# A four-layer transformer chain: gelu in place, a fifth place of expert weights, batch 1's rows requested earlier, a new order of the steps

**Trace summary.** The page is one execution under the profiler, slowest core; times in us unless marked ns, Lnnn a source line. Parts: engine busy times, 40 slices in busy tenths (PEclk is TensorE's granted clock), DMA queues, the critical chain, the costliest instruction groups (busy, mean ns, idle before and its releaser), DMA issues.

```text
span 1922.5 us, 37968 instructions
## 1 busy us (share of the span) xinstructions
PE 1614.5 (84%) x13911; PEld 1054.3 (55%) x13911; DVE 1114.0 (58%) x2041; ACT 1190.7 (62%) x2786; POOL 790.1 (41%) x656
## 2 busy tenths in 40 slices
PE   3789767856987999999888998999778997797986
PEld 2222326735565765734665775544556876455563
DVE  5611655154776546666787456755776546575663
ACT  2598754611665898487645886688546872365571
POOL 1563233032544556166226355376116431452540
PEclk8699888965989999899898999899899997689897
DMA  5100004600113441011012540010003540110100
GB/s 163 64 2 1 1 28 128 180 27 13 38 41 115 126 125 41 7 42 26 18 36 85 158 129 24 17 28 24 12 29 104 161 120 10 38 34 19 37 19 12
DMA packets 77466, 109.58 MB, mean 57 GB/s; under 512 B 13935, under 2 KB 38755, under 8 KB 77155
## 3 DMA queue, kind: packets, MB, share of 16 engines
q1 hardware_dynamic: 71587, 98.24, 18.1%
q0 software_dynamic: 4096, 8.40, 1.5%
q10 hardware_dynamic: 1600, 0.52, 0.1%
HBM read 74.40 MB, written 15.93 MB: 47 GB/s over the span
## 4 chain that ended last, share of the span: by engine, by line
PE 49%; DVE 18%; ACT 10%; POOL 9%; issue 8%; SPq 2%; DMA 2%; DVEq 0%; POOLq 0%; ACTq 0%
PE PX L1383 6%; PE PX L968 5%; PE PX L1404 5%; PE PX L1201 3%; PE PX L1214 3%; POOL middle_arena L2489 3%; PE PX L1019 3%; PE PX L1305 2%; PE PX L1328 2%; ACT front_arena L1537 2%; PE PX L1443 2%; PE PX L1317 2%; PE PX L1422 2%; PE PX L1433 2%; POOL front_arena L2457 2%
## 5 line engine op out<-in xcount | busy, mean ns | idle before, releaser
L1537 ACT ACTIVATE front_arena<-PX 128x1024 f32<-128x1024 f32 (+3 forms) x288 | 225.9, 823 | 70.4 <-PE PX L1019 68.5
L2457 POOL TENSOR_TENSOR front_arena<-front_arena,tri 128x256 f32<-128x256 f32 x192 | 155.3, 820 | 206.9 <-ACT front_arena L1537 206.3
L2519 POOL TENSOR_TENSOR back_arena<-back_arena 128x512 f32<-128x512 f32 x96 | 144.9, 1514 | 203.6 <-DVE back_arena L2298 203.1
L1713 ACT ACTIVATE back_arena<-PX,fnm 128x128 f32<-128x128 f32 x384 | 136.0, 375 | 57.9 <-DVE fnm L2306 57.7
L1383 PE MATMUL PX<-wqkv,hT 128*128 128x512 f32 x288 | 161.7, 654 | 7.2 <-ACT hT L1672 6.2
L968 PE MATMUL PX<-front_arena 128*32 128x512 f32 (+3 forms) x1152 | 134.1, 540 | 20.4 <-POOL front_arena L2457 17.7
L2524 POOL TENSOR_TENSOR fy<-fm,minus_half 128x16 f32<-128x16 f32 x48 | 141.2, 2943 | 20.2 <-DVE fm L2324 18.8
L2306 DVE TENSOR_REDUCE fnm<-PX 128x4 f32<-128x512 f32 x96 | 66.3, 690 | 127.0 <-PE PX L1404 125.5
L1404 PE MATMUL PX<-back_arena 64*64 64x128 f32 x1536 | 108.5, 282 | 0.6 <-ACT back_arena L1756 0.6
L1404 PEld LDWEIGHTS PX<-back_arena 64*64 64x64 f32 x1536 | 84.7, 136 | 39.6 <-issue 39.1
L2489 POOL DMA_INDIRECT middle_arena<-y_rows,rows x64 | 64.5, 1007 | 97.9 <-DMA y_rows<-middle_arena 80.1
(11 more groups left out here) (443 smaller groups left out, 4071.4 us busy)
## 6 DMA issues: line engine op xcount, KB each, us to landing
W<-in_W SPq DMA_DIRECT2D x48, 258.0 KB, 3.5
W<-in_W SPq DMA_DIRECT2D x48, 256.0 KB, 3.2
back_arena<-back_arena SPq DMA_DIRECT2D x96, 128.0 KB, 2.4
middle_arena<-in_W SPq DMA_DIRECT2D x44, 258.0 KB, 3.2
middle_arena<-in_W SPq DMA_DIRECT2D x44, 256.0 KB, 2.9
xpos<-x_tables SPq DMA_DIRECT2D x48, 128.0 KB, 2.0
y_rows<-middle_arena SPq DMA_DIRECT2D x20, 256.0 KB, 3.8
middle_arena<-x_rows SPq DMA_DIRECT2D x8, 512.0 KB, 4.5
```

Of the source, the lines that this page charges most:

```text
L1537: act.activation(pb[:, :, 0:n], p[:, :, 0:n], ACT.Exp, scale=INV_SQRT_HD).then_inc(freed(b, "S", half, g, kc, jp), 1)
L1713: ins = act.activation(y.fP[:, h, :], p[:, c:c + 128], ACT.Exp, bias=y.fnm[:, h:h + 1], accum_out=y.fden[:, h:h + 1])
L2457: pool.tensor_tensor(pb, pb, tri[:, :].unsqueeze(1).to_broadcast([128, 2, 128]), ALU.mult).then_inc(of_front(b, "masked"), 1)
L2519: pool.tensor_tensor(y.T1[k % 2][:, hs, :], y.T1[k % 2][:, hs, :], y.T2[:, hs, :], ALU.add).then_inc(of_back(b, "rot"), 1)
```

**Old kernel.**

| | before |
|---|---|
| median time | 1913.15 us (1906.26 to 1914.19, 3 runs) |
| profiled execution | 1924.5 us, span 1922.5 us |
| TensorE matmul busy | 1614.5 us (84%) |
| ScalarE busy | 1190.7 us (62%) |
| VectorE busy | 1114.0 us (58%) |
| GpSimd busy | 790.1 us (41%) |
| mean granted TensorE clock | 0.90 |

**Reference program.**

```python
x = _layernorm(x + _L0_attn_ref(x, ...))   # two attentions, 16 heads of 8: causal, then a window of 32
x = _layernorm(x + _L0_ffn_ref(x, ...))    # 8 experts, 2 for each token, tanh-gelu between
x = _layernorm(x + _L1_attn_ref(x, ...))   # linear attention, a state of 64 x 64
x = _layernorm(x + _L1_ffn_ref(x, ...))    # two layers: local attention (8 heads of 64, window 64)
                                           # and a gated feed forward:
    a, g = jnp.split(h @ w1 + b1, 2, axis=-1)          # 341 + 341 columns
    x = x + (a * jax.nn.gelu(g, approximate=False)) @ w2 + b2
```

**Patch.** RUNS and BANKS are new tables; the steps, and the order of the steps within a stream, are as before. Stream G begins after three steps of F instead of thirteen. Behind the last step of M there stood four steps of B among those of C; now there are 21. GL is gone: ScalarE writes the gelu into its chunk of U once the earlier use of U by w2 has been read, and VectorE multiplies in place. The room of GL in back_arena holds a fifth place for expert weights, used by the middles of batches 1 to 3. The sync engine requests batch 1's rows before the zeroing of x_rows and the second group of weights rather than behind them.

```diff
 RUNS = """
-F13 G2 F2 G1 F2 G2 F3 B1 F3 G1 F2 G1 F2 G1 F2 G2 F6 G1 F6 G1 F5 G1 F1 G1
...
-B1 M4 B3 M1 B1 M1 B1 M3 C1 B1 C5 B1 C12 B1 C69 B1 C124
+F3 G1 F4 G1 F5 G1 F3 G2 F3 B1 G1 F3 G1 F1 G1 F3 G1 F2 G1 F8 G1 F2 G1 F5
...
+B2 M1 B2 M2 B1 M1 B1 M2 B4 M1 B1 M1 B2 M2 B2 M1 B1 M1 B9 M4 B1 M1 B4 M2
+B4 M1 B2 M1 B2 M2 B1 M1 B1 M2 B5 M2 B7 M1 B4 M5 B6 M1 B4 M1 B1 M1 B2 M1
+B2 M2 B1 M1 B1 M1 B2 M1 B1 M1 B1 M1 B1 M1 B2 M1 B1 M1 B1 M1 C6 B2 C2 B2
+C2 B1 C2 B1 C2 B1 C4 B1 C11 B1 C8 B1 C3 B1 C7 B1 C3 B1 C8 B1 C25 B1 C3 B1
+C10 B1 C5 B1 C19 B1 C13 B1 C57 B1 C21
 """
...
-        GL = [carve(ba, [128, 512]) for _ in range(2)]
+        more_w = [carve(ba, [128, ROW])]
...
-        last.GL = [carve(ma, [128, 512]) for _ in range(2)]
...
+        def weight_places(b):
+            return W12 + (more_w if b else [])
+
         def weights_in(b, j):
-            return j % WRING, sum(len(range(j % WRING, SLOTS, WRING)) for q in range(b)) + j // WRING + 1
+            n = len(weight_places(b))
+            return j % n, sum(len(range(j % n, SLOTS, len(weight_places(q)))) for q in range(b) if j % n < len(weight_places(q))) + j // n + 1
...
+                            load_x(1)
                             sp.wait_ge(sg("zeros"), ZEROS)
                             sp.dma_start(x_rows.rearrange("(p t) d -> p t d", t=SLOTS),
                                          main.Nb[:, 0:1, :].to_broadcast([128, SLOTS, 128])).then_inc(sg("x_zero"), 16)
                             for dst, s in second:
                                 sp.dma_start(dst, s).then_inc(sg("weights2"), 16)
-                            yield front_at(b, "toT", 0)
-                            load_x(1)
...
-                        ahead = WRING
+                        ahead = len(weight_places(b))
...
                         p = read(act, b, "fw1g", l, h, c)
-                        k = (2 * (DEPTH * PLACE[b] + l) + h) * len(CH) + c
-                        if k >= 2:
-                            act.wait_ge(of_back(b, "U"), k - 1)
-                        act.activation(y.GL[k % 2][0:m, :], p[0:m, :], ACT.Gelu,
+                        if c == 0:
+                            if h:
+                                read(act, b, "fw2", l, 0)
+                            elif l:
+                                read(act, b, "fw2", l - 1, 1)
+                            elif PLACE[b]:
+                                read(act, b - 1, "fw2", DEPTH - 1, 1)
+                        act.activation(y.U[0:m, c, :], p[0:m, :], ACT.Gelu,
                                        bias=fb1[0:m, l, 1, c:c + 1]).then_inc(freed(b, "fw1g", l, h, c), 1)
...
-                        if c == 0:
-                            if h:
-                                read(dve, b, "fw2", l, 0)
-                            elif l:
-                                read(dve, b, "fw2", l - 1, 1)
-                            elif PLACE[b]:
-                                read(dve, b - 1, "fw2", DEPTH - 1, 1)
                         p = read(dve, b, "fw1a", l, h, c)
                         is_free(dve, b, "fw1g", l, h, c)
-                        k = (2 * (DEPTH * PLACE[b] + l) + h) * len(CH) + c
                         frees(dve.scalar_tensor_tensor(out=y.U[0:m, c, :], in0=p[0:m, :], scalar=fb1[0:m, l, 0, c:c + 1],
-                                                       in1=y.GL[k % 2][0:m, :], op0=ALU.add, op1=ALU.mult), b, "fw1a", l, h, c)
+                                                       in1=y.U[0:m, c, :], op0=ALU.add, op1=ALU.mult), b, "fw1a", l, h, c)
                         signal(theirs(b, "U"))
```

More of the change, by code:

```diff
@@ new lines @@
+G1 F2 G1 F2 G1 F1 G2 F3 G2 F1 G1 F2 G1 F1 G1 F7 G2 F3 G1 F1 G1 F1 G1 F1
+G1 F1 G1 F3 G1 F5 G1 F2 G1 F2 G1 F2 G2 F2 G1 F1 G2 F3 G1 F7 G1 F1 G2 F3
+G1 F2 G2 F2 G1 F8 G1 F2 G3 F2 G3 F1 G4 F1 G2 F1 G1 F1 G5 F1 G2 F1 G2 F1
+G1 F1 G4 F3 G4 F1 G3 F2 G2 F2 G1 F2 G3 F4 G1 F4 G1 F6 G3 F1 G1 F2 G2 F1
+G3 F1 G2 F1 G1 F1 G4 F1 G1 M1 G1 M2 G1 M1 G3 M1 G2 M1 G2 M1 G1 M3 G1 M2
+G1 M2 G2 M1 G3 M2 G1 M1 G1 M1 G3 M2 G1 M2 G2 M2 G3 M3 G1 M1 F1 M1 G6 M3
+G2 M6 G1 M3 G1 F1 M4 G4 M1 G1 M1 G1 M1 G1 M1 G2 M1 F1 M11 G1 M6 F1 M1 B16
@@ new lines @@
+F1 B10 M1 B1 F1 B12 M1 B8 F1 B12 M1 B17 F1 B9 M1 B4 M1 B2 M1 F1 B3 M4 B3 M1
+B1 M2 F1 B1 M1 B2 M1 B1 M1 B1 F1 M1 F1 M1 F1 B1 M1 B1 F1 B8 M1 B5 M2 B2
+F1 B1 M1 B1 F2 M1 F1 B3 F1 B2 F1 M1 B3 M2 B1 M1 B1 F1 B2 F1 B2 F1 B4 F2
+M1 F1 M3 B2 M1 F2 B4 F2 B1 F2 M2 B1 F1 B5 F1 B1 F2 B1 M1 B2 M1 B1 M2 B4
+M1 F1 M1 B1 F1 B1 F2 M1 B1 F3 M1 B1 F1 B2 F1 B3 M1 F1 B1 F1 B4 M1 F1 M1
+B1 F1 B2 F1 B1 M1 B1 M1 F1 B1 M2 B5 F1 B2 M1 F3 B1 M1 B1 M1 B5 M1 F1 B1
+F2 M3 B1 M1 F1 M1 B1 M1 B1 M1 F1 M1 B2 F3 M2 B6 M1 F3 B1 F4 B1 F1 B3 F2
@@ new lines @@
+B2 F1 B1 F5 B6 F1 B2 F3 B1 F1 B2 F3 B2 F2 B4 F2 B2 F2 B2 F1 B4 F3 B2 F2
+B2 F2 B1 F1 B1 F1 B1 F3 B1 F2 B1 F2 B1 F1 B1 F2 B1 F1 B1 F2 B2 F2 B1 F1
+B4 F1 B1 F2 B1 F1 B3 F3 B2 F3 B1 F2 B1 F1 B1 F1 B1 F1 B4 F1 B1 F1 B1 F1
+B1 F4 B1 F6 B4 F1 B1 F2 B2 F1 B4 F1 B1 F2 B3 F1 M1 B1 F1 M1 F1 M1 B2 M1
+F1 B1 M1 B1 F1 M1 B3 F1 B1 F1 M1 F1 B1 F1 M2 B1 M2 B1 M1 B1 M1 B1 F1 M2
+B3 F1 B1 F1 B1 M1 B2 F1 M1 B2 M1 B3 F1 B1 M1 B2 F1 M2 B6 M3 F1 M2 B1 F1
+B3 F1 B4 F1 M2 B2 M1 B1 M1 B2 F1 B1 F1 B3 F1 B1 M3 B2 M2 B1 F1 B2 F1 B1
@@ new lines @@
+F1 B1 M4 B2 F1 B2 M3 F1 B1 M2 F2 B1 F1 B2 M1 B1 M1 B6 F2 B3 M1 B1 F1 B3
+M2 B1 F1 B3 M1 B3 M1 B1 F1 B1 F1 B1 M1 B2 M1 F1 B1 F1 B2 F1 B1 M1 B1 M1
+F4 B1 F2 B2 M1 F1 B1 M1 F1 B1 F1 B1 M1 B1 M1 B3 M1 B2 F1 B2 F1 B1 F1 M1
+B1 M1 B1 M1 F2 M1 B1 F1 B2 F1 B1 M2 F2 B3 F1 B1 M1 F2 B1 F4 B2 F2 B1 F1
+B1 F1 B1 F2 B1 F1 B1 F2 B1 F5 B1 F1 B4 F2 B2 F2 B1 F2 B1 F3 B1 F2 B2 F3
+B1 F3 B1 F2 B2 F1 B1 F1 B1 F1 B1 F1 B2 F1 B2 F1 B1 F3 B1 F1 B1 F2 B1 F1
+B1 F1 B3 F1 B2 F1 B1 F2 B2 F1 B1 F3 B3 F2 B2 F1 B4 F1 B2 F1 B2 F4 B2 F1
@@ L333 @@
+B1 F4 B1 F1 B3 F3 B2 F1 B1 F2 B1 F1 B1 F6 B4 F1 B1 F3 B3 F2 B3 F1 B2 F1
+B1 M1 B1 M1 B1 M1 B1 M2 B1 M1 B1 M2 B2 M2 B6 M2 B1 M1 B1 M3 B5 M1 B5 M1
+B2 M1 B2 M2 B1 M1 B1 M2 B4 M1 B1 M1 B2 M2 B2 M1 B1 M1 B9 M4 B1 M1 B4 M2
[3 more added lines that the diff above has]
+C10 B1 C5 B1 C19 B1 C13 B1 C57 B1 C21
 """
@@ L377 @@
 BANKS = """
[L378 to L392, removed]
@@ L393 @@
-534701625473016254701362547013625470316524703165247031652470316
+4026026026206250462062062506206206420620620652062062602604260526026020626026026026042602602605260260
+2602602604260260260526026026026026024602602605260260260260260246026020626052650620720260526026026026
+0260260260264206206206206265206206202506206205620642062064206204620620620642056425064206026024602465
+0426402546024604526026402602645675640176576423057642013576457642053176540237615476032541765402376157
+6575647026574657436574102576576054270520654206734567026541720650427026057624012651236510267256072560
@@ new lines @@
+2020527502607423005020472401572405270642307267402670620472024605207360527601527604725647560475206523
+6750212620256056270265026056723570260202057260572402020574235074202507420275042670126562075267560207
+5206200705260420720520627025062075270657426574306265426751067425062702025026026450546726407564756726
+0547625404765267565765475064275067506274065235674026065021672540126451264752460756270256506726507260
+5275027625027502506247647601266431026741206742316425674202672670202604275062072506275607567250462702
@@ new lines @@
+6405260726052305625062072506250260720572020260474720642072062027042650260262562670526072650762507206
+2402506240126524026504206572657430126057020654276502640260270520620645423670257405674156274567456012
+3765760576452674052670562470564230165423645026471054236702405462370456420564730456420675132675401326
+7540136725476031605640256704250762401576234015762345706214375062437150624315706243157620341567203154
+7620315462701354627013546207153462071534620715346207153462701534627015346270534162705346271053462715
@@ L394 @@
+304627153460271534627015346270153462071354620713546201735462017
 """
@@ L611, in build @@
         main.SQb, main.T1, main.T2, main.V, main.Vsh, main.fP, main.fPT = SQb, T1, T2, V, Vsh, fP, fPT
-        main.fOT, main.fqT, main.fkT, main.U, main.GL = fOT, fqT, fkT, U, GL
+        main.fOT, main.fqT, main.fkT, main.U = fOT, fqT, fkT, U
         last = Room()
@@ L815, in load_up @@
                         k = weights_in(b, j)[0]
-                        sp.dma_start(W12[k][:, 0:UP], A["W12"][bass.ds(e, 1), :, 0:UP].rearrange("o p n -> (o p) n")).then_inc(sg(f"up_in{k}"), 16)
+                        sp.dma_start(weight_places(b)[k][:, 0:UP], A["W12"][bass.ds(e, 1), :, 0:UP].rearrange("o p n -> (o p) n")).then_inc(sg(f"up_in{k}"), 16)
                 def load_down(b, js):
@@ L821, in load_down @@
                         k = weights_in(b, j)[0]
-                        sp.dma_start(W12[k][:, UP:ROW], A["W12"][bass.ds(e, 1), :, UP:ROW].rearrange("o p n -> (o p) n")).then_inc(sg(f"down_in{k}"), 16)
+                        sp.dma_start(weight_places(b)[k][:, UP:ROW], A["W12"][bass.ds(e, 1), :, UP:ROW].rearrange("o p n -> (o p) n")).then_inc(sg(f"down_in{k}"), 16)
```

(6 more changed lines are left out.)

**Predicted.** TensorE was taken to bound the kernel over most of its length. From 1913 us, 10 (tail), 3 (start) and 2 (fifth place) came off, gelu 0, giving 1898; new collisions made 1901 us likeliest, range 1883 to 1921 us.

**Effect.** The kernel needs nearly the same time, 0.49% less.

| | before | after |
|---|---|---|
| median time, 19 executions each | 1914.19 us | 1907.16 us |
| lowest and highest | 1905.82 to 1927.67 us | 1891.37 to 1917.51 us |
| profiled execution | 1924.5 us, span 1922.5 us | 1907.4 us, span 1905.3 us |
| TensorE matmul busy | 1614.5 us (84%) | 1619.6 us (85%) |
| ScalarE busy, operations | 1190.7 us, 2786 | 1186.0 us, 2782 |

The ratio of the times is 0.9951, 95% interval 0.9932 to 0.997: 9 us less (6 to 13). That is 0.49%, at the very edge between the prediction's "within half a per cent" (0.31) and "faster" (0.53).

What follows compares the result with a forecast made beforehand.

Steps and rivals of the forecast that it cites:

- within half a per cent: Whole kernel: the case that the time stays within half a per cent of before, chance 0.31.
- faster: Whole kernel: the case that the changed kernel is faster by more than half a per cent, chance 0.53.
- The tail: Last batch's final layers, from 1,600 us: seventeen moved steps fill TensorE's gaps, about 20 us moved, 10 us gained.
- The start: First 50 us: batch 1's norm and projection fit into TensorE's wait for VectorE's split queries, 3 us gained.
- The fifth place: Expert weights: a fifth place can take away only TensorE's waits for them, 2 us gained.
- Gelu in place: Experts' gelu: work unchanged and VectorE's dependence on it stays, 0 us.
- Collisions in the middle: Middle of the span: a wholly new order brings new collisions, 3 us lost.
- the way named for a larger loss: The 1,300 us between start and tail: TensorE waits at new places, 26 us given back, ending near 1924 us; slower, chance 0.16.

Runs made afterwards that it cites:

- The first part alone: The kernel before with batch 1's rows requested early and steps 0 to 315 of 1732 from the new order: 1914.33 us, ratio 0.999.
- the middle part alone: The kernel before with steps 315 to 1308 of 1732 from the new order: 1930.82 us, ratio 1.0059.

**Why the direction and the range were right, and which steps were not.**

The prediction was 1901 us (1883 to 1921), mostly from the tail. Measured: 1907.16 us against 1914.19, 9 us by the ratio.

**The main cause** is the last part of the new order, from step 1308 of 1,732 on, in which the last batch's experts and linear attention and then its last two layers run. With it alone in the old kernel the time was 7 us lower (ratio 0.9962), and with it alone undone in the changed kernel the gain was gone (1.0006 instead of 0.9951). From the 10,297th matmul, where it begins, to the end the old order took 524.5 us and the new one 509.2 (mean of six traces each). The first part alone gave 2 us (0.999), the middle part alone cost 11 us (1.0059), gelu in place gave nothing (0.9993), and with four places instead of five the time stayed (0.9948).

- *The tail, predicted 10 us: size right, mechanism half wrong.* The step was: 17 steps of the stream before leave the crowded stretch and fill about 60 us of idle TensorE time behind it, 20 us moved and 10 gained. The steps were well sized (with them moved TensorE worked about 21 us less in front of the last middle's final product), and such room was there: the stretch behind the last middle took 132 matmuls more in 279.3 instead of 279.1 us. But moving those 17 steps and nothing else left the time where it was (1.0013, 0.9987 to 1.0039). The last middle's final steps are a chain that needs its time whether TensorE has other work or not; without the 17 steps TensorE stood idle in one wait of 22.3 us for the normed rows from VectorE. The new order also spreads the steps that stay: up to the last middle's final product TensorE idled 30.6 us (mean of six traces) instead of 50.2 us with the bare move, and that stretch took 229.9 us instead of 241.2 with the bare move and 245.4 in the old order. The prediction saw that the last steps "are a chain too" and took half of the 20 us off for it; that this decides whether anything is gained it did not see.
- *The start, predicted 3 us: not contradicted.* The first 315 steps alone gave 2 us (interval from 7 us faster to 3 us slower), and the lead of about 7 us that their trace has near 300 us was gone near 360 us. In the whole new order more is kept: at the 3,690th matmul it is 5 us ahead (564.6 against 569.2 us, mean of six and of five traces). These steps need the early request: with batch 1's rows requested late, the new order lost 18 us, as VectorE waited 23.5 us for rows that batch 0's rotation then waited behind.
- *The fifth place, predicted 2 us: cannot be told.* TensorE waited 6.6 us for expert weights with five places and 8.6 us with four, but the kernel without the fifth place measured as fast (0.9948 against 0.9951, each known to 4 or 5 us).
- *Gelu in place, predicted 0: right*, 0.9993 alone.
- *Collisions in the middle, predicted 3 us: the term that was mis-sized, and not by the way it was thought of.* The price was taken from no row, and the way named for a larger loss was that TensorE waits at new places. The middle of the order alone cost 11 us (7 to 16). From the 3,690th to the 10,297th matmul, which both orders reach with the same work done, the old order took 820.9 us (mean of six traces, 817.4 to 824.5) and the new one 830.8 (six, 828.0 to 834.4). TensorE did not wait more: it was without a matmul for 76.6 us in the old and 73.7 us in the new order. Its granted clock was at the lower level for 71.1 and 112.1 us, and the same matmuls took 13 us longer.

The forecast was 12 us less (1913 to 1901), the measurement 9. That they lie so close is in part luck: the middle was underrated by 8 us, and with each part's own measured time in its place (2 and 7 us less, 11 more) the sum would have been 2 us more than before. Read at equal work in the traces the pieces do add up: 5 us less up to the 3,690th matmul, 10 more to the 10,297th, 15 less behind it, 10 less in all.

What stays open: the parts run alone do not add up. First, middle and last part give +2 us, all together with the early request -6 (0.9971). Their intervals are about 5 us wide each side, so chance can hold most of it. The last part also leans on the steps just before it: joined at step 1308 to the old order it took 55.8 us for its first 383 matmuls (one trace), and 45.7 us in the changed kernel; half of these 10 us are idle TensorE (14.0 against 9.1 us), and the clock was at its lower level for 20.5 instead of 6.8 us. Which gaps make the clock fall more often in the middle of the new order is not shown, and no mixed order removed the loss: giving steps 997 to 1286 back their old order returned 5 us there and lost as much at the join, and with steps 505 to 1286 given back the stretch from the 3,690th to the 10,297th matmul still took 830.2 us (one trace).

**What to carry to other kernels.**

Steps moved out of a crowded stretch pay only if that stretch then gets shorter. If a dependent chain sets its length, spread the filler that remains along the chain as well (here the move alone gave nothing, and with the spreading 7 us), and test the move by itself. When a schedule is new as a whole, look for points at which old and new have issued the same work, and compare the times there: they tell the parts that gain (here 15 us in the last quarter) from those that lose (here 10 us in the middle), and they let each be run alone. Compare only counts at which both have truly issued the same matmuls: here, eight matmuls behind such a count, the two orders stand on either side of a wait of 12 to 15 us, and the new one would seem 19 us ahead instead of 7. Compare the clock too, and not only the idle time: the part that lost here idled less. A step of a new stream put at the front of an in-order engine's queue needs its data requested as much earlier.

**What the runs showed of the hardware.**

Small idle gaps may cost twice, once by themselves and again in the clock behind them. Here is TensorE's granted clock near 1,177 us in the changed kernel, and near 1,211 us in the kernel before (windows, clock third from the right):

```profile
1167.00:1177.00 10.00, 6.89 (x87) 4.67 (x84) 8.85 (x18) 7.49 (x27) 8.99 (x10) 1.00 0.11 28
1177.00:1195.00 18.00, 17.88 (x131) 9.46 (x132) 16.32 (x25) 9.70 (x29) 8.96 (x10) 0.53 0.00 1
```

```profile
1200.00:1211.00 11.00, 9.37 (x83) 7.35 (x81) 8.15 (x13) 6.69 (x10) 3.91 (x4) 1.00 0.00 0
1211.00:1222.00 11.00, 11.00 (x57) 6.65 (x56) 6.35 (x12) 2.64 (x5) 2.37 (x3) 0.53 0.01 1
```

The clock fell to its lower level, half of the full one, for 17.1 and for 10.2 us, after 10 us with 6.9 and 11 us with 9.4 of matmuls (the longest gap ahead of the first was 2.2 us, at 1,176 us), and TensorE was busy almost all the time while it was low. Over the whole stretch from 1,073 to 1,398 us (before: 1,074 to 1,393) TensorE idled less in the new order, 24.0 us against 26.3, and still had the low clock for 44.4 us against 23.9. So the sum of the gaps does not tell the clock; what about their places does is not shown. What a fall costs is read in the timeline of the changed kernel, sixteen equal matmuls ahead of the fall and in it:

```profile
1136.17 1.09 PE L1407 MATMUL PX<-back_arena 64*64 64x128 f32 x16
...
1146.47 1.96 PE L1407 MATMUL PX<-back_arena 64*64 64x128 f32 x16
```

1.09 us become 1.96. By the Trainium skill, page "TensorE: Matmul & The Clock Gate", section "What's actually happening", the clock has these two levels, 1.2 and 2.4 GHz, and goes by how busy the engine has been. The traces agree with the first: every clock record of the fourteen is at the full or the half level. On the second they show falls behind gaps, but also more low clock in the order that idled less.

The clock also goes with the time among executions of one and the same kernel: over 31 executions of the kernel before on one chip, time and mean granted clock have a correlation of -0.87, and 0.01 of clock goes with 11 us. That is more than the whole change, and it may be why a pair of traces could show 17 us where the medians differ by 7: the profiled execution of the kernel before (1924.5 us) had 0.900, its other executions 0.905 on the mean.

Tables of ScalarE were reloaded 74 times before and 70 times in the new order, at 1,283 ns each in the traces, 5.1 us of ScalarE. The Trainium skill has the same 1,283 ns for the load (page "ScalarE: Activation LUTs", section "What ACT_TABLE_LOAD costs"). The drain that the section adds to it does not show here: the next operation began 12 ns behind the load (median of 74 and of 70). The number of reloads did not decide the time: the kernel with the middle of the new order alone had 71 reloads and was the slower one, 1.0059.
